# A decoder layer on one core: the opening loads in halves and pieces, a fourth query product ahead of the first turn, values turned before keys, two low parts of the output weights by GpSimd

**Profiler page.** The page is one execution under the profiler, slowest core; times in us unless marked ns, Lnnn a source line. Parts: engine busy times, 40 slices in busy tenths (PEclk is TensorE's granted clock), DMA queues, the critical chain, the costliest instruction groups (busy, mean ns, idle before and its releaser), DMA issues.

```text
span 911.7 us, 19433 instructions
## 1 busy us (share of the span) xinstructions
PE 865.2 (95%) x5812; PEld 721.7 (79%) x5812; DVE 678.3 (74%) x2061; ACT 548.0 (60%) x1665; POOL 484.3 (53%) x792
## 2 busy tenths in 40 slices
PE   5889999999899999999999999998999999999993
PEld 5778888888787788888888887777778778877773
DVE  4788888898787977787787876758874675666556
ACT  4666556665675766565766666656745645564563
POOL 5156555565665646554655531227760781583387
PEclk9899999999999999999999999999999999999997
DMA  5654445544494946584674638534002002001001
GB/s 185 210 177 137 157 117 182 163 136 159 153 240 138 289 137 196 150 266 121 187 199 144 187 110 266 191 108 162 1 24 70 1 3 91 1 1 46 1 1 47
DMA packets 79411, 117.49 MB, mean 129 GB/s; under 512 B 8416, under 2 KB 42208, under 8 KB 78688
## 3 DMA queue, kind: packets, MB, share of 16 engines
q1 hardware_dynamic: 75888, 112.81, 39.8%
q10 hardware_dynamic: 3440, 3.67, 1.3%
HBM read 58.25 MB, written 17.31 MB: 83 GB/s over the span
## 4 chain that ended last, share of the span: by engine, by line
PE 58%; DVE 5%; POOL 2%; SPq 2%; ACT 2%; DMA 2%; issue 2%; POOLq 0%; DVEq 0%; ACTq 0%
PE bank L161 44%; PE bank L1475 4%; PE bank L2000 3%; PE bank L1461 2%; PE bank L1498 2%; PE bank L1502 1%; SPq L692 1%; DVE stats L1902 1%; DVE w_ffn L1687 1%; ACT prob L1081 1%; DMA xres<-in_x 1%; POOL hT L1795 1%; PE bank L1410 1%; DVE y L1916 1%; DMA fd<-raw 0%
## 5 line engine op out<-in xcount | busy, mean ns | idle before, releaser
L1081 ACT ACTIVATE prob<-bank,nmax 128x128 f32<-128x128 f32 (+1 forms) x512 | 209.6, 432 | 28.2 <-DVE nmax L1226 25.3
L161 PE MATMUL bank<-w_ffn,hT 128*128 128x512 f32 x768 | 188.7, 396 | 1.1 <-DVE w_ffn L1687 0.9
L1226 DVE CUSTOM_DVE_ANT_0 bank<-bank,mask 128x128 f32<-128x128 f32 (+1 forms) x512 | 168.1, 386 | 2.7 <-DVE cv L1174 2.3
L161 PEld LDWEIGHTS bank<-w_ffn,hT 128*128 128x128 f32 x768 | 140.2, 188 | 30.1 <-issue 1.3
L904 POOL TENSOR_TENSOR zone<-raw,zone 128x256 fp32r<-128x256 f32 x128 | 95.7, 780 | 59.2 <-ACT zone L1035 59.2
L1475 PE MATMUL bank<-ident,prob 128*128 128x128 f32 x768 | 120.3, 280 | 1.0 <-ACT probT L1094 0.9
L1094 ACT ACTIVATE probT<-bank 128x512 f32<-128x512 f32 x97 | 58.5, 604 | 97.2 <-PE bank L1502 96.9
L161 PE MATMUL bank<-xT,w_q 128*128 128x256 f32 x768 | 107.0, 293 | 4.6 <-DVE o L1247 3.9
L1081 ACT ACTIVATION_READ_ACCUMULATOR prob<-bank,nmax 128x1 f32 x512 | 110.9, 217 | 0.0
L161 PEld LDWEIGHTS bank<-xT,w_q 128*128 128x128 f32 x768 | 103.1, 200 | 9.8 <-DVE o L1247 3.8
L1856 ACT ACTIVATE ht<-bank,cols 128x128 f32<-128x128 f32 x192 | 72.4, 459 | 53.1 <-PE bank L2000 53.1
(11 more groups left out here) (131 smaller groups left out, 1506.8 us busy)
## 6 DMA issues: line engine op xcount, KB each, us to landing
q<-stage SPq DMA_DIRECT2D x192, 128.0 KB, 2.6
k<-kstage SPq DMA_DIRECT2D x48, 256.0 KB, 4.2
x<-xres SPq DMA_DIRECT2D x16, 512.0 KB, 4.6
raw<-in_ent_wT SPq DMA_DIRECT2D x32, 256.0 KB, 4.0
raw<-in_ent_pw SPq DMA_DIRECT2D x32, 256.0 KB, 4.5
raw<-in_path_w SPq DMA_DIRECT2D x8, 512.0 KB, 3.6
xres<-in_x SPq DMA_DIRECT2D x8, 512.0 KB, 3.8
x1b<-x SPq DMA_DIRECT2D x8, 512.0 KB, 5.2
```

Source lines behind the costliest of these rows:

```text
L161: ins = t.matmul(out, lhs(a, k), rhs(b, k), start=first and n == 0 and m == 0, stop=last and n == len(kts) - 1 and m == 2, skip_group_chec ...
L1081: ins = s.activation(prob[:, u, c * width:(c + 1) * width], banks[u][:, c * width:(c + 1) * width], ACT.Exp, scale=-1.0, bias=nmax[:, i % ...
L1226: ins = v.tensor_tensor_reduce(scored, scored, mask[:, S - width:S], scale=-1.0, scalar=3e38, op0=ALU.add, op1=ALU.min, accum_out=nmax[:, ...
```

**Timings so far.**

| | us |
|---|---|
| median of 3 runs (lowest to highest) | 912.0 (910.7 to 914.36) |
| the profiled execution's own time | 913.52 |
| span in the profile | 911.7 |
| PE / PEld busy | 865.2 (95%) / 721.7 (79%) |
| DVE / ACT / POOL busy | 678.3 (74%) / 548.0 (60%) / 484.3 (53%) |
| mean granted clock of TensorE | 0.985 |
| DMA packets / moved | 79411 / 117.49 MB |

**Computes.**

```python
x = _layernorm(x + attn(x, Wq, Wk, Wv, Wo))            # 4 KV heads, each used by 4 heads, causal softmax
x = _layernorm(x + xattn(x, ctx, Wq, Wkv_expand, Wout)) # keys and values from the context, causal softmax
...
# feed-forward
amp = sigmoid(x @ amp_w + amp_b); ph = tanh(x @ ph_w + ph_b) * pi
h = (cos(ph) + sin(ph)) * amp
for l in range(2):
    ent = (h @ ent_w[l] + ent_b[l]) @ ent_pw[l] + ent_pb[l]
    h = _layer_norm(h + ent, ln3_g[l], ln3_b[l])
    t = einsum('bsd,pdf->pbsf', h, path_w[l]) + path_b[l]
    mod = cos(phase[l]) + sin(phase[l])
    h = _layer_norm(h + sum(t * mod, paths), ln4_g[l], ln4_b[l])
x = _layernorm(x + h)
```

**Change tried.**

- The first loads come in another order and in parts: the key weights, two halves of x, four pieces of the query weights (re-laid on the host so that a piece is one contiguous block, each with a semaphore of its own, borrowed from the feed-forward part, whose two waits go from 16 to 32), then the value weights. The phases are loaded from ScalarE's queue.
- The high and low parts of x are made per half, behind those of the key weights; the key product of the prologue waits for the low part of each half in turn. Two pieces of query weights are split ahead of the prologue's products instead of one, and the later ones are one product ahead.
- The prologue makes all four query products (it made three; the fourth was a filler of the first step of the first turn).
- SyncE issues the load of the second x behind the stacking of query group 1; it was behind that of the keys. The sine of ScalarE stays behind the key product.
- In the first turn's second step the values are turned (`vt`) before the keys of the next turn are made (`sk`).
- The low parts of the last two pieces of the output weights are made by GpSimd, in the last step of the first turn, instead of VectorE.

```diff
@@ -263,13 +263,13 @@
         U, out = ("fu", None), [[], [], [], []]
         if own == "self":
-            out[0] += [("vt", 0), ("sq", 2), ("sq", 3)] if wo else [("sv", 1), ("sq", 3)]
+            out[0] += [("vt", 0), ("sq", 2), ("sq", 3)] if wo else [("sv", 1)]
             if after == "self" and wo:
                 out[1] += [("sk", 0), ("sv", 0)]
                 out[2] += [(wo, 0), ("sq", 0)]
                 out[3] += [(wo, 1), ("sq", 1)]
             elif after == "self":
-                out[1] += [("sk", 0), ("vt", 0)]
+                out[1] += [("vt", 0), ("sk", 0)]
                 out[2] += [("sq", 0), ("sv", 0)]
@@ -340,7 +340,8 @@
 BY_VECTOR = ("eb",)
 UNITS_OF_STEP = 3
-PROLOGUE = [("sk", 0), ("sq", 0), ("sq", 1), ("sq", 2)]
+PROLOGUE = [("sk", 0)] + [("sq", i) for i in range(NG)]
+SINE_BEHIND = ("sk", 0)
 SPLIT = ("sk", "sq", "ck", "cq", "x1t", "xt")
@@ -555,7 +556,9 @@
         w_raw[n] = zone_raw[:, raw_at:raw_at + width]
         raw_at += width
-    s_wraw = {n: sem(f"s_raw_{n}") for n in w_raw}
+    s_wraw = {n: sem(f"s_raw_{n}") for n in w_raw if n != "w_q"}
+    s_wq = ffn.s_wraw
+    s_x0a, s_x0h, s_x0l = sem("s_x0a"), sem("s_x0h"), sem("s_x0l")
     PARKED = 2 + KT
@@ -583,9 +586,13 @@
 
     def by_rows(n, off):
-        return [(n, [W(h, off + c, D) for h in range(2)], w_raw[n][:, c:c + D]) for c in range(0, w_raw[n].shape[1], D)]
-
-    SELF_PIECES = by_rows("w_k", OFF_K) + [("w_q", [by_columns(w_q[:, h, :], i) for h in range(2)], by_columns(w_raw["w_q"], i)) for i in range(KT)] + \
+        return [(s_wraw[n], [W(h, off + c, D) for h in range(2)], w_raw[n][:, c:c + D]) for c in range(0, w_raw[n].shape[1], D)]
+
+    def raw_query(i):
+
+        return w_raw["w_q"][:, i * D:(i + 1) * D]
+
+    SELF_PIECES = by_rows("w_k", OFF_K) + [(s_wq[i], [by_columns(w_q[:, h, :], i) for h in range(2)], raw_query(i).rearrange("p (k n) -> p k n", k=KT)) for i in range(KT)] + \
                   by_rows("w_v", OFF_V) + by_rows("w_o", OFF_WO)
...
@@ -663,12 +671,14 @@
                 q.dma_start(A["fd"][l, 1].rearrange("p k d -> k p d")[k], pair[:, 0, :]).then_inc(s_pst, 16)
 
-            q.dma_start(xT_raw, xT_of[0]).then_inc(s_xT, 16)
+            def load_query(i):
+                q.dma_start(raw_query(i), A["w_q"][i]).then_inc(s_wq[i], 16)
+
             load_weights("w_k")
-            load_weights("w_q")
-            for l in range(NL):
-                rows = slice(l * WROWS, (l + 1) * WROWS)
-                q.dma_start(waves[rows, :].rearrange("r (w q) -> r w q", w=NP), A["phase"][l * NP * KT:(l + 1) * NP * KT, :].rearrange("(w k) (g q) -> (k g) w q", w=NP, q=WQ)).then_inc(s_phase, 16)
+            q.dma_start(xT_raw[:, 0:KT // 2, :], xT_of[0][:, 0:KT // 2, :]).then_inc(s_x0a, 16)
+            q.dma_start(xT_raw[:, KT // 2:KT, :], xT_of[0][:, KT // 2:KT, :]).then_inc(s_xT, 16)
+            for i in range(KT):
+                load_query(i)
             load_weights("w_v")
@@ -719,7 +729,8 @@
             for name in PROLOGUE:
                 stack(pro, name)
-                if name[0] == "sk":
+                if name == ("sq", 1):
+                    wait_alone(q, s_x0l, 1, s_passed)
                     wait_alone(q, s_xs, 1, s_passed)
@@ -856,10 +867,14 @@
             def piece_lo(n):
 
-                off, src = CROSS_PIECES[n - OUTPUTS][2], piece_home(n - OUTPUTS)[0]
+                if n < OUTPUTS:
+                    _, (hi, lo), src = SELF_PIECES[n]
+                else:
+                    hi, lo = (W(h, CROSS_PIECES[n - OUTPUTS][2], D) for h in range(2))
+                    src = piece_home(n - OUTPUTS)[0]
                 g.wait_ge(s_whi, n + 1)
                 for c in halves:
-                    ins = g.tensor_tensor(W(1, off + c.start, HALF), src[:, c], W(0, off + c.start, HALF).bitcast(F32), ALU.subtract)
+                    ins = g.tensor_tensor(lo[:, c], src[:, c], hi[:, c].bitcast(F32), ALU.subtract)
                 ins.then_inc(s_plo, 1)
@@ -936,6 +951,9 @@
                     if t.own == "self" and i == (1 if t is last_self else 3 if t is first else 2):
                         path()
+                    if t is first and i == 3:
+                        for n in LAST_OUTPUTS:
+                            piece_lo(n)
                     if i == (0 if t is last_self else 1) and t.after == "cross":
@@ -973,8 +991,8 @@
                 for n in range(first, last):
                     if n < OUTPUTS:
-                        name, (to, _), src = SELF_PIECES[n]
-                        s.wait_ge(s_wraw[name], 16)
+                        s_raw, (to, _), src = SELF_PIECES[n]
+                        s.wait_ge(s_raw, 16)
                     else:
@@ -1047,18 +1065,25 @@
                 ffn.h0_hi(s, m, m + 1)
 
+            xT_of = A["xT"].rearrange("(k p) (b s) -> b p k s", p=P, b=B)
+            H = KT // 2
+            for l in range(NL):
+                rows = slice(l * WROWS, (l + 1) * WROWS)
+                s.dma_start(waves[rows, :].rearrange("r (w q) -> r w q", w=NP), A["phase"][l * NP * KT:(l + 1) * NP * KT, :].rearrange("(w k) (g q) -> (k g) w q", w=NP, q=WQ)).then_inc(s_phase, 16)
+            weights(0, KEYS)
+            s.wait_ge(s_x0a, 16)
+            s.activation(xT[:, 0, 0, 0:H, :], xT_raw[:, 0:H, :], ACT.Copy).then_inc(s_x0h, 1)
             s.wait_ge(s_xT, 16)
-            s.activation(xT[:, 0, 0, :, :], xT_raw, ACT.Copy).then_inc(s_x0, 1)
-            weights(0, KEYS + 1)
+            s.activation(xT[:, 0, 0, H:KT, :], xT_raw[:, H:KT, :], ACT.Copy).then_inc(s_x0, 1)
+            weights(KEYS, KEYS + 2)
             for n, name in enumerate(PROLOGUE):
                 projection(pro, name)
-                weights(KEYS + 1 + n, min(KEYS + 2 + n, QUERIES))
-                if n == 0:
+                weights(min(KEYS + 2 + n, QUERIES), min(KEYS + 3 + n, QUERIES))
+                if name == SINE_BEHIND:
                     s.wait_ge(s_mod, MOD_LINKS - 1)
                     s.activation(waves, waves, ACT.Sin).then_inc(s_sin, 1)
             weights(QUERIES, VALUES)
 
-            xT_of = A["xT"].rearrange("(k p) (b s) -> b p k s", p=P, b=B)
             x1_of = A["x1"].rearrange("b (t p) d -> b p t d", p=P)
@@ -1131,12 +1156,15 @@
                     else:
                         (hi, to), src = (W(h, CROSS_PIECES[n - OUTPUTS][2], D) for h in range(2)), piece_home(n - OUTPUTS)[0]
-                    if n in BY_GPSIMD:
+                    if n in BY_GPSIMD or n in LAST_OUTPUTS:
                         continue
                     v.wait_ge(s_whi, n + 1)
                     done = 1
+                    if n == OUTPUTS:
+                        v.wait_ge(s_plo, len(LAST_OUTPUTS))
+                        done += len(LAST_OUTPUTS)
                     if n - 1 == BY_GPSIMD[-1]:
-                        v.wait_ge(s_plo, len(BY_GPSIMD))
+                        v.wait_ge(s_plo, len(LAST_OUTPUTS) + len(BY_GPSIMD))
                         done += len(BY_GPSIMD)
@@ -1209,12 +1237,15 @@
                 pr.drain(t, name, ins)
 
-            v.wait_ge(s_x0, 1)
-            v.tensor_tensor(xT[:, 0, 1, :, :], xT_raw, xT[:, 0, 0, :, :].bitcast(F32), ALU.subtract).then_inc(s_xs, 1)
-            weights(0, KEYS + 1)
+            weights(0, KEYS)
+            H = KT // 2
+            for half, s_hi, s_lo in ((slice(0, H), s_x0h, s_x0l), (slice(H, KT), s_x0, s_xs)):
+                v.wait_ge(s_hi, 1)
+                v.tensor_tensor(xT[:, 0, 1, half, :], xT_raw[:, half, :], xT[:, 0, 0, half, :].bitcast(F32), ALU.subtract).then_inc(s_lo, 1)
+            weights(KEYS, KEYS + 2)
             for n, name in enumerate(PROLOGUE):
                 projection(pro, name)
-                weights(KEYS + 1 + n, min(KEYS + 2 + n, QUERIES))
+                weights(min(KEYS + 2 + n, QUERIES), min(KEYS + 3 + n, QUERIES))
             weights(QUERIES, VALUES)
@@ -1364,7 +1395,15 @@
                 kind, i = name
                 tok, own, nxt = slice(i * P, (i + 1) * P), t.par, 1 - t.par
-                if kind == "sk":
+                if kind == "sk" and t is pro:
+                    free(t, name)
+                    out = pr.tile(t, name, banks)[:, 0:S]
+                    for kts, s_lo in (((0, 1), s_x0l), ((2, 3), s_xs)):
+                        t_.wait_ge(s_lo, 1)
+                        ins = split_products(t_, out, lambda h, c: W(h, OFF_K + c * KV, KV), lambda h, c: xT[:, nxt, h, c, :], kts,
+                                             first=kts[0] == 0, last=kts[-1] == KT - 1)
+                    pr.filled(t, name, ins)
+                elif kind == "sk":
                     t_.wait_ge(s_xs, t.lin(1, 2))
@@ -1433,7 +1472,6 @@
 
             t_.wait_ge(s_const, 5)
-            t_.wait_ge(s_xs, 1)
             for name in PROLOGUE:
@@ -1516,11 +1554,13 @@
                             t_.wait_ge(s_wlo, C_KEYS)
                         if t is last_self and name == ("cq", 0):
-                            t_.wait_ge(s_plo, len(BY_GPSIMD))
```

(12 more changed lines are left out.)

**After the run.** The kernel needs nearly the same time, 0.33% less.

The kernel went from 911.04 us to 908.51 us (medians of 20 runs each), a ratio of 0.9967 with a 95% interval of 0.9955 to 0.9979: 0.33% faster, about 3.0 us by the ratio (the two medians are 2.5 us apart). The two profiled executions show more than that, 911.7 against 904.8 us of span, because the one of before was a long one among its runs (913.52, median 911.04) and the one of after a short one among its own (906.72, median 908.51).

A forecast was written before the change was run, and what follows sets the result against it. The first 60 us were taken as bound by a serial chain (load, split, product, stack, scores) and ScalarE-VectorE handovers, TensorE only later. Terms -3.8, -1.3, -1.5, -0.4 make -7.0, with +0.5 against: -6.5, so 905.5 us (902.0 to 910.0).

The forecast's parts named there:

- The copy of the first query group comes at 11.2, the scores at 15.7, -3.8: Prologue: ScalarE's copy right behind the first query product at 11.2 instead of 14.97, scores at 15.7 instead of 19.53: -3.8 us.
- The wait for the sine is the costlier one: Prologue: ScalarE stands 2.11 us for GpSimd's chain; with phases before the weights the chain is over by about 9.
- Without the fourth query product, and with the values turned first, the first turn loses 2.8 us: First turn: second group's maxima and exponentials come earlier, -1.3 us; outputs don't wait 1.80 us for the values, -1.5.
- VectorE loses two splits, -0.4 at most: First turn: VectorE is freed of two splits of 0.69 us each, saving 0.4 us at most.
- GpSimd's four operations and the later x, +0.5: Some 2.9 us of GpSimd work ahead of the second turn's split of x, and second x landing later: +0.5 us.
- both conflicts: GpSimd's four operations ahead of the second turn's split of x, and the second x landing later than now: +0.5 us.
- the row of 2.80 us: Second turn: the low parts of x take GpSimd 2.80 us and are wanted soon after.

**Why the prediction was right in direction and twice too large in size.**

The forecast was 905.5 us (902 to 910), a gain of 6.5 us out of 7.0 saved and 0.5 given back. Measured: 908.51 from 911.04, a ratio of 0.9967, some 3.0 us by the ratio and 2.5 by the medians of 20 runs (the forecast started from 912.0, the median of three). Inside the range and faster as forecast, but less than half the gain, and 0.33% where over 0.5% had been given 0.64.

The main cause of the outcome: the opening brings TensorE's first scores 3.19 us forward (16.34 instead of 19.53), the first turn saves its old waits, and TensorE pays about as much in new ones. From 16 to 60 us its waits sum to 6.1 us before and 6.2 us after (6.2 again in a repeat of the changed kernel), though the two largest before (1.9 and 1.8 us, for VectorE) are gone and two for GpSimd (3.7 us together, 3.0 in the repeat) are new. What is kept comes from before 16 us: the first wait is 6.2 instead of 7.6 us and one of 0.7 us is gone, 2.1 us (1.5 in the repeat). Counted to the same point of the work, the first matmul of the output product with 390 matmuls ahead of it, TensorE was idle for 14.4 us before and for 12.5 us after (13.0 in the repeat): 1.4 to 1.9 us less, where the forecast had counted 6.5. Some clock is added to that: the mean granted clock over runs on one chip was 0.9895 instead of 0.9874. Among the runs of one kernel 0.001 of clock goes with about 0.5 us, so this is worth some 1.1 us, an estimate from 150 runs of the seven kernels tried.

Step by step:

- The copy of the first query group comes at 11.2, the scores at 15.7, -3.8. Right in mechanism, 0.6 us too large: 11.74 and 16.34, so -3.2 (-2.6 in a repeat, where the scores started at 16.96). The key product starts at 6.20, not at 5.7: ScalarE's copy of the key weights waits for their load until 3.79, and its copy of the first half of x, for which the low part then waits, comes only behind it, at 4.66. The product ends at 9.2, not at 8.6.
- The wait for the sine is the costlier one. Half true. With that wait alone taken out of the kernel before (its phases loaded from ScalarE's queue), the copy came 1.4 us earlier and the time was 0.2% longer (ratio 1.002, 1.0004 to 1.0035): the stacking of the queries ran into the load of the second x, issued 0.64 us ahead of it, and TensorE waited 4.22 us there and 3.24 us for a stacking in the second turn. In the changed kernel x is issued behind the stacking of query group 1, and the first scores waited 0.33 us for their stacking; with x put back ahead of the query stackings it was 2.74 us. The forecast did not value that.
- Without the fourth query product, and with the values turned first, the first turn loses 2.8 us. The waits named are gone: ScalarE's 1.08 us and the 1.80 us for the values. But they did not add up to 2.8. From the first scores to the first outputs it took 11.93 us before, 12.85 in the changed kernel, with the new wait of 1.67 us and a product at low clock in it, and 11.41 in its repeat, with a wait of 1.77. With x loaded early it was 9.17, but from later scores: the outputs started at 28.03, against 28.37 in that repeat. With the opening alone and the first turn as before, the kernel took 910.74 against 911.89 us (0.9984, 0.9971 to 0.9998), while the whole change gave 0.9967 and 0.996: these parts, with the two splits that went from VectorE to GpSimd, are worth something like 0.2%, which these intervals don't separate cleanly.
- VectorE loses two splits, -0.4 at most. The term was too small: TensorE's wait for VectorE in the second turn, 1.89 us, is gone; with the splits given back to VectorE it was 1.90 us again, and the kernel took 909.09 against 907.98 us.
- GpSimd's four operations and the later x, +0.5. This is the step that failed. TensorE waited 1.67 us for the late x and 2.04 us for the split behind the four operations, 3.7 us together (3.0 in a repeat). The forecast had named both conflicts and the row of 2.80 us, and gave no reason for so low a price; the split of x ended at 53.36 where TensorE had been ready at 51.37. With it fails the adding up: each removed wait was counted in full, down to the end of the kernel, without asking what TensorE would wait for next.

Undoing these two parts did not return the rest. With the second x loaded ahead of the query stackings the kernel took 907.5 us, with that and the output weights given back to VectorE 908.4, against 907.98 for the repeat of the changed kernel (medians of 12 runs): TensorE then waited 2.74 and 2.35 us for the stacked queries instead. So neither undoing, nor both, gave the 3.7 us back in the time: SyncE's queue, GpSimd, VectorE and ScalarE are each close to holding TensorE in these two turns (the waits that appeared are 1.8 to 2.7 us), and most of what leaves one arrives at another. That also is why a forecast that adds up the removed waits was too large.

The one profile of before is not typical either. In it TensorE lost about 4.2 us to its lower clock in the first two turns (6.67 against 3.97 us for one sequence, 4.65 against 3.13 for one product). The forecast took no term from that, so it did not fail by it, but together with slower matmuls in the opening it makes the pair of profiles look like a gain of 6.9 us where 20 runs of each give about 3.

Left open: why the kernel with both parts undone, whose waits from 16 to 60 us sum to only 5.6 us, is no faster in the median (908.4); its mean granted clock over 12 runs was 0.9874 against 0.9895 of the changed kernel beside it, worth some 1.1 us by the estimate above, which fits, but was not tested. Nor was it tested why the kernel with x loaded early has the lower clock of 0.9869. And which of the fourth query product, the order of values and keys, and the output weights carries the 0.2% of the first turn was not taken apart, other than that giving the output weights back to VectorE brought no gain.

**What to carry to other kernels.**

A saved wait counts only up to the next thing that comes ready there: before adding up removed waits, list for the same steps when every other operand is ready (the other transfers in the same queue, the other user of the helper engine), and take the latest. When a step of a chain moves forward, look at which big transfer it now lands behind; here a 512 KB load issued 0.64 us ahead of the small ones made TensorE wait 4.22 us, and the wait that had been removed was 2.11. Compare the sum of the critical engine's waits up to the same instruction, not single rows and not the same microsecond, and never the spans of two single executions when the effect is under 1%.

**What the runs showed of the hardware that was not expected.**

- A short stand of TensorE is followed by its lower clock in some executions and not in others of the same kernel: behind the wait of 1.67 us at 25.20 twelve matmuls took 2.93 us, behind the wait of 1.77 us in the repeat they took 1.70 us (at 25.88). With the second x loaded early and the output weights back with VectorE, twelve matmuls soon behind a wait of 2.35 us took 1.60 us, and the shorter wait of 1.79 us later on was followed by the low clock (0.66 granted from 40 to 45 us). Runs of the changed kernel spread from 903.89 to 911.96 us, with a granted clock of 0.993 for the quickest and 0.985 for the slowest.
- The query stackings of the first 22 us (nine transfers of 128 KB) landed in a median of 2.4 us where the 512 KB of x were issued 2.26 us ahead of the first of them, and in 4.1 us where that was 0.64 us.
- Matmuls of the opening are slow while the profile's granted clock stands at 1.00: in the kernel before the first twelve took 2.90 us and the 36 behind them 7.41, where twelve of the same shape later took 1.60.
- One and the same 1 MB broadcast took from 4.3 to 9.0 us to land, by the variant of the kernel.
